# Key blocks of two self attentions made from the product bank by VectorE, with the bias in the same operation

## What was changed

The key copy and `k_t` are gone. VectorE reads the key product from the bank, adds the bias column and multiplies by the table of heads, in one operation. It waits for ScalarE's last read of the bank (the query copy in sa, the gate's activation in wa), and the next group's transposition waits for VectorE's read. The blocks are laid out by head, sequence and key instead of sequence, head and key, and the score products read them with a stride. In wa four stages are placed at later ticks.

```diff
     "wa": dict(
-        RSTD=6, NORMED=5, TURN=7, COPY=9, PRODUCT=12, SPLIT=13, BLOCK=16, SCORE=19, BOUND=20, MAXIMUM=23, SHIFT=23,
+        RSTD=6, NORMED=5, TURN=10, COPY=11, PRODUCT=13, SPLIT=14, BLOCK=16, SCORE=19, BOUND=20, MAXIMUM=23, SHIFT=23,
...
-    k_t = mem.sbuf("k_t", [P, 2, BG, S])
-    k_blocks = [mem.sbuf(f"k_blocks{i}", [P, BG, H // 2, S]) for i in range(2)]
+    k_blocks = [mem.sbuf(f"k_blocks{i}", [P, H // 2, BG, S]) for i in range(2)]
...
             pe.wait_ge(xn_done, first + g.n + 1)
             if g.n >= 1:
-                pe.wait_ge(gate_done if windowed else q_copied, g.n)
+                pe.wait_ge(k_blocked, first + g.n)
             bank_freed(pe, "qk", g.n)
             nc.tensor.transpose(qk_bank[:, 0:P], xn[:, g.parity, :], const["identity"]).then_inc(xn_turned, 1)
...
-                    mm = nc.tensor.matmul(score_banks[b * S:(b + 1) * S, half, 0:HALF_HEADS * S],
+                    mm = nc.tensor.matmul(score_banks[b * S:(b + 1) * S, half, 0:HALF_HEADS * S].rearrange("p (h k) -> p h k", h=HALF_HEADS),
                                           q_t[dims, g.parity, b, :],
-                                          k_blocks[g.parity][dims, b, :, :].rearrange("p h k -> p (h k)"),
+                                          k_blocks[g.parity][dims, :, b, :],
                                           start=not windowed, stop=True)
...
             act.wait_ge(qk_product, first + g.n + 1)
             if g.n >= 2:
-                act.wait_ge(k_blocked, first + g.n - 1)
-            nc.scalar.activation(k_t[:, g.parity, :, :].rearrange("p b k -> p (b k)"), qk_bank[:, 2 * P:3 * P],
-                                 ACT.Identity, bias=b_k).then_inc(k_copied, 1)
-            if g.n >= 2:
                 act.wait_ge(scored, first + g.n - 1)
...
-            dve.wait_ge(k_copied, first + g.n + 1)
+            if windowed:
+                dve.wait_ge(gate_done, g.n + 1)
+            else:
+                dve.wait_ge(q_copied, g.n + 1)
             if g.n >= 2:
                 dve.wait_ge(scored, first + g.n - 1)
-            nc.vector.tensor_tensor(
-                k_blocks[g.parity][:, :, :, :],
-                k_t[:, g.parity, :, :].rearrange("p b (o k) -> p b o k", o=1).broadcast_to([P, BG, HALF_HEADS, S]),
-                const["head_in_half"].rearrange("p (a h o) -> p a h o", a=1, o=1).broadcast_to([P, BG, HALF_HEADS, S]),
-                ALU.mult).then_inc(k_blocked, 1)
+            nc.vector.scalar_tensor_tensor(
+                out=k_blocks[g.parity][:, :, :, :].rearrange("p h b k -> p h (b k)"),
+                in0=qk_bank[:, 2 * P:3 * P].rearrange("p (o t) -> p o t", o=1).broadcast_to([P, HALF_HEADS, P]),
+                scalar=b_k,
+                in1=const["head_in_half"].rearrange("p (h o) -> p h o", o=1).broadcast_to([P, HALF_HEADS, P]),
+                op0=ALU.add, op1=ALU.mult).then_inc(k_blocked, 1)
...
-    ends = {"qk": (gate_done, GROUPS) if windowed else (q_copied, done), "v": (v_blocked, done),
+    ends = {"qk": (k_blocked, done), "v": (v_blocked, done),
```

More of the change, by code:

```diff
@@ L722 @@
 ATTENTION_SIGNALS = """
-    prepared xn_done xn_turned xn_copied qk_product q_copied k_copied k_blocked v_product
+    prepared xn_done xn_turned xn_copied qk_product q_copied k_blocked v_product
     v_blocked scored bounded maxed shift_done exped p_turned p_copied pv_done inverted z_normed z_turned
@@ L747, in attention_buffers @@
     scaled = [mem.sbuf(f"scaled{i}", [P, 3]) for i in range(2)]
-    return (xn, xn_t, q_t, k_t, k_blocks, v_blocks, shifted, maxima, probs, probs_t, inv_den, z_rows, z_t, x_bias, scaled)
+    return (xn, xn_t, q_t, k_blocks, v_blocks, shifted, maxima, probs, probs_t, inv_den, z_rows, z_t, x_bias, scaled)
 def self_attention(nc, mem, shared, banks, timing, norm, next_norm, bank_freed, buffers, signals, windowed, inner=None):
@@ L772, in self_attention @@
         w_o, bias = weight("sa_o"), row("sa_bo")
-    (xn, xn_t, q_t, k_t, k_blocks, v_blocks, shifted, maxima, probs, probs_t, inv_den, z_rows, z_t, x_bias, scaled) = buffers
+    (xn, xn_t, q_t, k_blocks, v_blocks, shifted, maxima, probs, probs_t, inv_den, z_rows, z_t, x_bias, scaled) = buffers
     scaled = scaled[windowed]
@@ L784, in self_attention @@
     z_of = z_bank[:, 0:NHG * VW].rearrange("p (g c) -> p g c", g=NHG)
-    (prepared, xn_done, xn_turned, xn_copied, qk_product, q_copied, k_copied, k_blocked, v_product,
+    (prepared, xn_done, xn_turned, xn_copied, qk_product, q_copied, k_blocked, v_product,
      v_blocked, scored, bounded, maxed, shift_done, exped, p_turned, p_copied, pv_done, inverted, z_normed, z_turned,
```

## The computation

```python
# layer 0 (in the kernel: sa)
q = split_heads(x @ Wq + bq)
k = split_heads(x @ Wk + bk)
v = split_heads(x @ Wv + bv)
scores = jnp.einsum('bhqd,bhkd->bhqk', q, k) / math.sqrt(hd)
probs = jax.nn.softmax(jnp.where(causal, scores, -10000.0), axis=-1)
ctx = jnp.einsum('bhqk,bhkd->bhqd', probs, v)
return ctx @ Wo + bo
# layer 1 (in the kernel: wa): the 32 tokens are within its window of offsets,
# so that it is a causal attention with a bias by distance and head
qkv = xn @ qkv_w + qkv_b
scores = q . shift(k, delta) * scale + pos_bias
gate = jax.nn.sigmoid(xn @ gate_w + gate_b)
attn_out = flat * gate @ out_w + out_b
```

## Where the time went without the edit

| of the kernel before | value |
|---|---|
| time, median of 3 runs | 174.79 us |
| profiled execution: its own time; span of its slowest core | 175.15 us; 173.3 us |
| TensorE (PE) matmul busy over the span | 148.5 us, 86% |
| VectorE (DVE) busy | 131.7 us, 76% |
| ScalarE (ACT) busy | 110.5 us, 64% |
| GpSimd (POOL) busy | 59.0 us, 34% |
| 68 to 82 us: PE, DVE, ACT busy | 10.45, 10.13, 7.19 of 14.00 us |
| 108 to 121 us: PE, DVE, ACT busy | 12.05, 12.24, 7.98 of 13.00 us |
| 121 to 134 us: PE, DVE, ACT busy | 12.80, 10.62, 10.39 of 13.00 us |
| key blocks (L1023), all 8 | 9.8 us of DVE, 1222 ns each |
| key copies (L958), all 8, from 71.2 to 131.3 us | 3.0 us of ACT, 374 ns each |
| a plain DVE product of 128x128 out of a bank (L1493) | 280 ns each |

### Its profile

How to read it: one execution, slowest core, us unless ns; L and a number is a source line. 1 busy time by engine, 2 the same in 40 slices (tenths; PEclk the granted TensorE clock), 3 DMA queues, 4 the chain that set the end, 5 groups by cost and what they waited for, 6 DMA issues and landing times.

```text
span 173.3 us, 4841 instructions; the slowest of 8 cores (170.8 to 173.3 us)
## 1 busy us (share of the span) xinstructions
PE 148.5 (86%) x1624; PEld 113.6 (66%) x1624; DVE 131.7 (76%) x512; ACT 110.5 (64%) x345; POOL 59.0 (34%) x108
## 2 busy tenths in 40 slices
PE   0669999899999998698779879899999888889993
PEld 0328668677777766466457656668777567679992
DVE  1475867888798885588888799999878746479894
ACT  0353898788988989247763456556598574584540
POOL 0329090452890140530022332247440556520000
PEclk9999999999999999969996999999999999999999
DMA  4699999999100000000000000000000000000011
GB/s 114 138 319 170 236 309 346 292 219 308 72 2 6 0 0 4 2 4 2 0 4 0 6 0 0 0 6 0 4 0 4 0 4 2 2 0 4 0 30 30
DMA packets 5367, 11.42 MB, mean 66 GB/s; under 512 B 608, under 2 KB 3552, under 8 KB 5216
## 3 DMA queue, kind: packets, MB, share of 16 engines
q1 hardware_dynamic: 4336, 10.34, 21.4%
q10 hardware_dynamic: 1008, 0.79, 1.8%
HBM read 10.86 MB, written 0.26 MB: 64 GB/s over the span
## 4 chain that ended last, share of the span: by engine, by line
PE 60%; DVE 18%; issue 8%; ACT 8%; POOL 2%; DMA 2%; DVEq 0%; ACTq 0%; POOLq 0%
PE all_banks L412 9%; PE all_banks L524 6%; PE all_banks L426 6%; PE all_banks L509 5%; PE all_banks L1834 5%; PE all_banks L1848 4%; PE all_banks L491 4%; PE all_banks L845 3%; PE all_banks L872 2%; DMA all_keys_t<-in_ctx_t_dram 2%; PE all_banks L856 2%; PE all_banks L880 2%; DVE attention_k_blocks L1023 1%; PE all_banks L894 1%; PE all_banks L1578 1%
## 5 line engine op out<-in xcount | busy, mean ns | idle before, releaser
L554 ACT ACTIVATE xa_probs<-xa_masked,xa_neg_max 128x257 f32<-128x257 f32 x64 | 31.8, 500 | 2.2 <-DVE xa_neg_max L571 2.2
L571 DVE CUSTOM_DVE_ANT_0 xa_masked<-all_banks,xa_mask 128x257 f32<-128x257 f32 x64 | 24.5, 421 | 8.2 <-PE all_banks L524 8.1
L543 ACT ACTIVATE xa_probs_t<-all_banks 128x512 f32<-128x512 f32 x32 | 18.9, 590 | 10.2 <-PE all_banks L412 9.5
L412 PE MATMUL all_banks<-all_constants,xa_probs 128*128 128x128 f32 x128 | 20.9, 287 | 1.1 <-ACT xa_probs_t L543 1.0
L412 PEld LDWEIGHTS all_banks<-all_constants,xa_probs 128*128 128x128 f32 x128 | 14.6, 147 | 5.2 <-issue 4.4
L426 PE MATMUL all_banks<-all_keys_t,all_matrices 128*128 128x257 f32 x32 | 12.0, 462 | 5.0 <-DMA all_keys_t<-in_ctx_t_dram 5.0
L524 PE MATMUL all_banks<-xa_k_t,xa_q_blocks 32*128 32x257 f32 x128 | 12.5, 462 | 1.9 <-DVE xa_neg_max L571 1.4
L1834 PE MATMUL all_banks<-late_x_t,all_matrices 128*128 128x256 f32 x40 | 11.9, 388 | 0.5 <-ACT moe_gate L1863 0.5
L554 ACT ACTIVATION_READ_ACCUMULATOR xa_probs<-xa_masked,xa_neg_max 128x1 f32 x64 | 12.2, 191 | 0.0
L388 POOL TENSOR_TENSOR xa_own_inv<-xa_inv_den,all_constants 128x512 f32<-128x512 f32 x4 | 4.2, 1050 | 23.0 <-DVE xa_inv_den L709 23.0
L1023 DVE TENSOR_TENSOR attention_k_blocks<-attention_k_t,all_constants 128x1024 f32<-128x1024 f32 x8 | 9.8, 1222 | 1.7 <-ACT attention_k_t L958 1.7
(11 more groups left out here) (244 smaller groups left out, 377.7 us busy)
## 6 DMA issues: line engine op xcount, KB each, us to landing
all_matrices<-in_matrices_dram SPq DMA_DIRECT2D x1, 2756.5 KB, 21.5
all_keys<-in_ctx_rows_dram SPq DMA_DIRECT2D x4, 512.0 KB, 19.4
all_keys_t<-in_ctx_t_dram SPq DMA_DIRECT2D x3, 514.0 KB, 11.2
xa_mask<-in_mask_dram SPq DMA_DIRECT2D x3, 514.0 KB, 15.9
all_keys_t<-in_ctx_t_dram ACTq DMA_DIRECT2D x4, 128.5 KB, 6.6
all_rows<-in_rows_dram SPq DMA_DIRECT2D x1, 384.5 KB, 12.8
xa_mask<-in_mask_dram SPq DMA_DIRECT2D x2, 128.5 KB, 6.2
xa_mask<-in_mask_dram SPq DMA_DIRECT2D x1, 257.0 KB, 9.4
```

The costliest lines, as they stand in the source:

```text
L412: mm = nc.tensor.transpose(turned[:, at:at + P], probs[s % 2][:, 2 * part + i, c * P:(c + 1) * P], const["identity"])
L543: nc.scalar.activation(probs_t[s % 2][:, 2 * part:2 * part + 2, :, :].rearrange("p i c k -> p (i c k)"), turned, ACT.Copy).then_inc(p_copi ...
L554: last = nc.scalar.activation(probs[s % 2][:, i, :], masked[s % 2][:, i, :], ACT.Exp, bias=neg_max[:, s, i:i + 1], scale=-1.0, accum_out=d ...
L571: nc.vector.tensor_tensor_reduce(masked[s % 2][:, i, :], scores[i][:, 0:KEYS], mask_add[:, s * KEYS:(s + 1) * KEYS], 1.0, BIG, ALU.add, AL ...
```

## Forecast, written ahead of the run

No engine was taken as full alone around the change, TensorE nearly so in the second attention. New waits (0.7 us first attention, 0.75 and 1.05 second) summed to 2.5 us; half given back left 1.3 more: 176.1 us, range 173.6 to 178.2.

## Measured

Change in run time: +3.1%.

The kernel after the change takes 181.18 us, the median of six runs (179.75 to 183.13), beside 174.84 us (174.09 to 175.97) for the kernel before in as many. The ratio is 1.031, with a 95% interval of 1.027 to 1.036: slower by 3.1%, outside the range that was given.

A forecast was written before the change was run, and what follows sets the result against it.

The forecast's parts named there:

- The operation's length: VectorE's key block, taking its scalar from a column: 1.28 instead of 1.22 us, eight times, 0.5 us in all.
- The removed copy shortens nothing ahead of the block: ScalarE loses eight copies of 0.37 us, but the key block then waits for the query copy or also the gate.
- The first attention: ScalarE's copy of the next group's transposition must follow the key block: 0.37 us a group, 0.7 us for two groups.
- The second attention: TensorE waits: bias products queued behind the transposition start after the key block, costing 0.75 and 1.05 us.
- the later transposition: Faster case, about 173.8 us: enough bi-attention work before it hides the block, and ScalarE's 0.25 us per group leave the chain.
- The discount: Freed ScalarE slots and other work's slack give back half of the 2.5 us sum, leaving 1.3 us more.

The follow-up runs named there:

- the late block: Kernel before with one wait added: VectorE's key block also waits for the query copy (first attention) or gate (second); 177.12 us beside 175.44 us, ratio 1.011.

## Looking back

### Why the prediction was wrong

The kernel was forecast to take 176.1 us, 0.7% more, in a range up to 178.2 us, and took 181.18 us beside 174.84 us, 3.1% more.

The lengths of stages named below run between the starts of score products (first to last group of an attention, and from the one attention to the other) on cores whose granted TensorE clock was 1.00 (the upper level, 2.4 GHz) in that stage. The kernel after is 5.57 us longer by them: 0.80 in the first attention, 2.07 between the two and 2.70 in the second.

**The main cause.** The key block on VectorE (1.28 us) now stands between two uses of one bank by TensorE, and the change's moved ticks put it where TensorE has little left to do meanwhile. A group of the second attention became a loop over three engines: score product, output products of the phase called bi, query and key products, query copy, gate, key block, transposition, bias products, score product. The first such round takes 5.64 us where TensorE alone, without a gap, set 4.22 us before; the next two take 5.14 and 5.55 us instead of 4.55 and 4.86. The waiting of the transpositions for the block is 4.4 us in the profile after, 3.2 of it in the second attention, and none before. The order alone, put into the kernel before with the old copy and the old VectorE operation kept, made 184.49 us beside 175.42 us, ratio 1.050; with the change's operation and waits but the old ticks it was 179.17 us beside 175.44 us, ratio 1.023 instead of 1.031.

**The operation's length: right.** The key block with its bias in the same operation was expected at 1.28 us instead of 1.22; it took 1282 ns.

**The removed copy shortens nothing ahead of the block: right.** VectorE waited for the query copy or the gate, as expected. Had the copy stayed under the new order, the kernel would have been 1.79 us longer still.

**The first attention: right.** The new wait was priced by ScalarE's copy of the next group's transposition, which would start later, 0.37 us for each of two groups, 0.7 us in all. In the profiles the exponential behind that copy starts 2.26 us after the block's start instead of 1.86, 0.40 us later. The time from the first to the last group's score product rose from 12.41 to 13.21 us.

**The second attention: the mechanism right, the size somewhat too large.** Bias products queued behind the transposition and exposed were expected to cost 0.75 and 1.05 us at two groups, 1.8 us. (By its own figures the second term is 1.09.) With the ticks of before the two rounds grew by 0.53 and 0.87 us, and the third by 0.18. Placing the bias products ahead of the transposition in the kernel after took 1.64 us off again, 0.76 of it in this attention.

**A hand-over left out.** The second attention's first group also hands the bank on, ahead of its own score product, and the sum had no term for it. With the ticks of before it shows in the part between the attentions, 0.55 us more; with the transposition's wait alone put into the kernel before it was 0.41 us. The change with the ticks of before thus cost 2.93 us, beside a sum of 2.5 us for what was priced.

**The step that failed: the moved ticks had no term in the sum.** The prediction named the later transposition only as a chance for TensorE to hide the block behind bi's work, and took the starts of the blocks from the profile before, as if they stayed. The move did the opposite. Before, the eight output products of bi came behind the query and key products and covered ScalarE's turn. With the ticks as the change has them they come ahead, 1.09 us in the chain, so ScalarE and VectorE start later, and little but the value products is left to run meanwhile. The three transpositions of the second attention wait 3.19 us for the block with the moved ticks and 1.44 us with the old ones. The moved ticks cost 2.64 us in all, nearly half of the 5.57: 1.52 between the attentions, where the first group of the second one starts late, and 1.12 in the second attention. The same ticks in the kernel before cost 1.65 us; with the new waits they cost 1 us more, because there a late query and key product delays the block, and the block now delays TensorE.

**The discount: wrong.** Half of the sum was expected back from ScalarE's freed slots and from slack. What was priced at 2.5 us measured 2.38 us with the ticks of before (0.80 and 1.58), so about 0.1 us came back and not half. This halving, the missing term of the ticks and the missing hand-over together make the forecast 1.3 us where 5.57 were lost.

**Why the order is needed at all.** The transposition could not just be left to run beside the key block: both use one bank. The Trainium skill, PSUM — Partial Sum Buffer, section "PSUM bank collisions raise a hardware error", says that two engines on the same bank and the same quarter of the partitions at one time is an error that the hardware does not arbitrate, reads included, whichever columns they touch. No run here lets two engines use this bank at one time, so no trace shows it. By that rule VectorE also has to wait for the gate's activation, although that reads other columns. In the profile after, VectorE's idle time that ended with the gate is 3.0 us. The gate's own part of it is smaller: in the round shown the query copy ended at 126.80 us and the gate at 127.07, 0.27 of 0.81 us. The Trainium skill, PSUM — Partial Sum Buffer, section "Engine vs sequencer instructions", says that matrix products start in program order. The trace agrees: the bias products, which need nothing from the block, start at 128.66 us, behind the transposition's 128.52.

**What stays open.** Of the 2.93 us that the change costs with the old ticks, the wait of the transposition made 2.34 us alone and the late block 1.70 us alone; they overlap, and how the rest is shared was not taken apart further. Bias products first together with the old ticks was not run, and neither was a bank of its own for the transposition, so whether the change can be made to pay stays open.

### What to carry to other kernels

Taking a copy out of a bank away can lengthen the time that the bank is held: count the hand-over from its last reader to the next writer, not the engine time saved. Then walk the queue of the engine that waits there and ask what stands behind the wait that does not need it; here moving the bias products ahead of it was worth 1.6 us. Where a change moves places in a queue as well, redraw the order of that queue and price it: a move that cost 1.65 us alone cost 2.64 us once a new wait had closed the loop.

### What the runs showed of the hardware

A VectorE operation with 1,024 elements a row that reads a bank, adds a column and multiplies by a broadcast table took 1282 ns, 60 ns above the plain product of the same size out of SBUF (1222). The stride of the new layout cost the score products nothing: they took a mean of 418 ns in the kernel after and 417 before.

```profile
L879 PE MATMUL all_banks<-attention_k_blocks,attention_q_t 64*32 64x256 f32 x128 | 5.7, 418 | 0.0
```

And before:

```profile
L880 PE MATMUL all_banks<-attention_k_blocks,attention_q_t 64*32 64x256 f32 x128 | 5.8, 417 | 0.6 <-DVE attention_k_blocks L1023 0.6
```

The figures of a stage agreed to 0.1 us on all eight cores of a kernel in the second attention, while the times of one kernel spread over 1.6 us or more; a stage's own length told these kernels apart better than their times did. In the first attention the length goes with TensorE's granted clock: in the kernel before 12.4 us on cores with a mean of 1.00 in that stage and 12.8 to 13.0 us on cores with 0.89. Between the attentions a mean of 0.95 goes with 32.3 to 32.4 us instead of 31.3.
